# A four-stage graph network: gather numbers from group-ordered rows, and attention's node words in bf16 parts

## The edit

1. Attention. The node's score and the running shift, two fp32 words for each node, reach the edges by the product `to_edges`. They are now each cut into three bf16 parts (`words6`; the score's parts are made once a pass in `er3` and `er4`, the shift's by two VectorE subtractions an item), the matrix `OHT_A` is bf16 with four buffers where it had two, the product has 6 columns of bf16 where it had 2 of fp32, and a VectorE reduction adds the three parts up on the edge side. TensorE's wait before it is for that reduction where it was for the last of three later operations.
2. Pass 0. The gather numbers are made from `packed` read in the order of groups: one transfer of 32 rows a partition and three VectorE operations a chunk (`sources`), where there were six smaller operations and 16 transfers of two words a partition. The unpacking runs two chunks ahead, where it ran five.
3. The first table is stored from `ACC`, where the rows are made, without the copy to `Y`.
4. The second row of the schedule, the first group of each item, is gone.

The diff, cut to its core:

```diff
-AHEAD = 5
+AHEAD = 2
...
-                             Y[:, :, :].rearrange("p t c -> p (t c)")).then_inc(table_stored, 16)
+                             (Y if n else ACC)[:, :, :].rearrange("p t c -> p (t c)")).then_inc(table_stored, 16)
...
-                        sp.wait_ge(src_in, i * (16 * BODY) + 16 * BODY)
+                        sp.wait_ge(src_made, i + 1)
...
-                    move(pair[:, r, 0:1], small["er"][:, bass.ds(t, 1)]).then_inc(b_done, 1)
+                    move(words6[:, r, 0:4], er4[:, bass.ds(t, 1), :].rearrange("p a k -> p (a k)")).then_inc(b_done, 1)
...
                 def shift(g, r, u):
-                    last, first = pair[:, (r - 1) % 8, 1:2], RESw[:, u + LAG:u + LAG + 1]
+                    last, first = words6[:, (r - 1) % 8, 4:5], RESw[:, u + LAG:u + LAG + 1]
+                    now, rest = words6[:, r, 4:5], words6[:, r, 5:6]
                     v.wait_ge(a_done, g * 3 + (3 * kb + 3))
-                    need(v, shift_ready, g + kb)
+                    need(v, last_made, g + kb)
                     need(v, dm_done, g + (kb - 6))
-                    v.scalar_tensor_tensor(pair[:, r, 1:2], last, first, sr["a2"][:, r:r + 1],
-                                           ALU.max, ALU.min).then_inc(shift_ready, 1)
+                    v.scalar_tensor_tensor(now, last, first, sr["a2"][:, r:r + 1], ALU.max, ALU.min).then_inc(last_made, 1)
+                    yield
+                    v.wait_ge(last_made, g + (kb + 1))
+                    v.tensor_tensor(rest, now, upper(now), ALU.subtract).then_inc(split_made, 1)
+                    yield
+                    v.wait_ge(split_made, g + (kb + 1))
+                    v.tensor_tensor(words6[:, r, 6:7], rest, upper(rest), ALU.subtract).then_inc(shift_ready, 1)
+                    yield
 
                 def exponents(g, r):
 
-                    e0 = g * 2 + 2 * kb
-                    nodes_of = ps_e[r % 2][:, 0:2 * CA].rearrange("p (s k) -> p k s", k=2)
+                    e0 = g * 3 + 3 * kb
                     v.wait_ge(of_edge, g + (kb + 1))
-                    v.tensor_tensor(u_[:, r, :], EL[:, r, :], nodes_of[:, 0, :], ALU.add).then_inc(e_done, 1)
+                    v.tensor_reduce(both[:, r % 2, :, :], ps_e[r % 2][:, 0:6 * CA].rearrange("p (s n k) -> p s n k", n=2, k=3),
+                                    AX.X, ALU.add).then_inc(e_done, 1)
                     yield
                     v.wait_ge(e_done, e0 + 1)
+                    v.tensor_tensor(u_[:, r, :], EL[:, r, :], both[:, r % 2, :, 0], ALU.add).then_inc(e_done, 1)
+                    yield
+                    v.wait_ge(e_done, e0 + 2)
                     v.scalar_tensor_tensor(w_[:, r, :], u_[:, r, :], slope, u_[:, r, :],
                                            ALU.mult, ALU.max).then_inc(e_done, 1)
                     yield
                     need(v, p_ready, g + (kb - 7))
-                    v.wait_ge(e_done, e0 + 2)
-                    v.tensor_tensor(arg_[:, r, :], w_[:, r, :], nodes_of[:, 1, :], ALU.add).then_inc(arg_ready, 1)
+                    v.wait_ge(e_done, e0 + 3)
+                    v.tensor_tensor(arg_[:, r, :], w_[:, r, :], both[:, r % 2, :, 1], ALU.add).then_inc(arg_ready, 1)
...
                     edges = exponents(g - 3, (u - 3) % 8) if live(3) else iter(())
+                    running = shift(g - 2, (u - 2) % 8, u - 2) if live(2) else iter(())
                     if live(0):
                         own_scores(g, u, u % 8, words)
                         one_hot(g, u, u % 4)
...
                     next(edges, None)
-                    if live(2):
-                        shift(g - 2, (u - 2) % 8, u - 2)
+                    next(running, None)
+                    next(edges, None)
+                    next(running, None)
                     if live(5):
                         add_up(g - 5, (u - 5) % 8, words[u - 5 + LAG] >> 9)
+                    next(running, None)
...
+            v.tensor_copy(small["c"][:, :], small["r"][:, :]).then_inc(table_made, 1)
...
-                    own.count(v.scalar_tensor_tensor(local, tile_of, -float(P), local, ALU.mult, ALU.add))
-                    own.count(v.tensor_scalar(itmp[:, 1, :], buf[:, :, SRC_AT].bitcast(I32), 7, None,
-                                              ALU.logical_shift_right))
-                    own.count(v.tensor_scalar(itmp[:, 0, :], buf[:, :, SRC_AT].bitcast(I32), P - 1, None,
-                                              ALU.bitwise_and))
-                    own.wait()
-                    v.scalar_tensor_tensor(SRCI[:, at], itmp[:, 0, :], float(TP), itmp[:, 1, :],
-                                           ALU.mult, ALU.add).then_inc(unpacked, 1)
+                    v.scalar_tensor_tensor(local, tile_of, -float(P), local, ALU.mult, ALU.add).then_inc(unpacked, 1)
+
+            def sources(j):
+
+                v.wait_ge(group_in, j * 16 + 16)
+                need(v, src_made, j)
+                words = group_rows[:, :, SRC_AT].bitcast(I32)
+                own.count(v.tensor_scalar(itmp[:, 0, :], words, P - 1, None, ALU.bitwise_and))
+                own.count(v.tensor_scalar(itmp[:, 1, :], words, 7, None, ALU.logical_shift_right))
+                own.wait()
+                v.scalar_tensor_tensor(SRC[:, ds(j * (2 * BODY), 2 * BODY)], itmp[:, 0, :], float(TP), itmp[:, 1, :],
+                                       ALU.mult, ALU.add).then_inc(src_made, 1)
...
-                    v.tensor_copy(Y[:, :, 0:D], ACC[:, :, 0:D]).then_inc(table_made, 1)
                     for j in range(1, AHEAD):
+                        sources(j)
                         unpack(j)
                 v.wait_ge(table_made, layer + 1)
-                three_parts([table_parts[:, :, k, :] for k in range(3)], Y[:, :, 0:D], sums_of)
+                if layer:
+                    three_parts([table_parts[:, :, k, :] for k in range(3)], Y[:, :, 0:D], sums_of)
+                else:
+                    three_parts([table_parts[:, :, k, :] for k in range(3)], ACC[:, :, 0:D], Y[:, :, 0:D])
+                    v.wait_ge(table_stored, 16)
...
+                er3_k = [er3[:, :, k] for k in range(3)]
+                three_parts(er3_k, nodes(small["er"]), nodes(small["a"]))
+                own.wait()
+                own.count(v.tensor_copy(er4[:, :, 1:4], er3[:, :, :]))
+                own.count(v.tensor_copy(er4[:, :, 0], nodes(small["er"])))
...
-                    need(a, of_edge, g + (kb - 1))
-                    a.activation(OHT_A[:, r % 2, :, :], ps_m[r % 2][:, :].rearrange("p (s c) -> p s c", s=CA),
+                    need(a, of_edge, g + (kb - 3))
+                    a.activation(OHT_A[:, r % 4, :, :], ps_m[r % 2][:, :].rearrange("p (s c) -> p s c", s=CA),
...
-                def to_groups(i):
-                    first = items_of(a, FIRST_OF, i, 0, 2 * NG - 2)
-                    need(a, src_in, i * (16 * BODY))
-                    for q in range(BODY):
-                        a.dma_start(SRC[:, ds(i * (2 * BODY) + 2 * q, 2)],
-                                    SRCI[:, bass.ds(first[q], 2)]).then_inc(src_in, 16)
+                def fetch_groups(j):
+                    need(a, src_made, j)
+                    a.dma_start(group_rows, packed[:, ds(j * (2 * BODY), 2 * BODY), :]).then_inc(group_in, 16)
 
                 for h in range(2):
                     a.wait_ge(scattered[h], KC // (2 * SLAB) * 16 * SLAB)
+                fetch_groups(0)
                 a.wait_ge(first_rows, 1)
                 fetch(0)
                 for j in range(AHEAD + 1):
+                    fetch_groups(j + 1) if j < AHEAD else None
                     store_e8(j)
                     if j < AHEAD:
                         fetch(j + 1)
-                    if j == RING - 1:
-                        to_groups(0)
-                a.wait_ge(unpacked, 2 * AHEAD + 1)
-                to_groups(1)
                 code_made(0, 0)
 
-                def each(i, fetching):
+                def each(i, sources):
                     a.wait_ge(unpacked, (i + AHEAD) * 2 + 3)
-                    if fetching:
-                        fetch(i + AHEAD + 1)
-                    to_groups(i + 2)
+                    if sources:
+                        fetch_groups(i + AHEAD + 1)
+                    fetch(i + AHEAD + 1)
                     code_made(0, i + 1)
-                    if fetching:
-                        store_e8(i + AHEAD + 1)
+                    store_e8(i + AHEAD + 1)
 
                 each(0, True)
-                with a.Fori(1, ITER - AHEAD - 1) as i:
+                with a.Fori(1, NCH - AHEAD - 1) as i:
                     each(i, True)
-                each(ITER - AHEAD - 1, False)
-                for i in range(ITER - AHEAD, NCH):
-                    to_groups_now = i + 2 <= NCH
-                    if to_groups_now:
-                        to_groups(i + 2)
-                    code_made(0, i + 1)
```

(108 more changed lines are left out.)

3 lines of the change are left out of this document (1 added, 2 removed).

## What the kernel has to compute

```python
h = relu(layernorm(x))
# 1: three hyperbolic layers; each gathers the source's row, weighs it and sums by destination
msgs = edge_weight[:, None] * ht[src]
agg = segment_sum(msgs, dst)
# 2 and 4: attention
e = leaky_relu(er[dst] + el)            # el: score of the source (2: and of the edge's attributes)
ex = exp(e - segment_max(e, dst)[dst])
alpha = ex / segment_sum(ex, dst)[dst]
out = segment_sum(alpha[:, None] * z[src], dst) + bias
# 3: a two-layer network on [x[src], x[dst], edge_attr], summed by destination
```

## The kernel as it stood

| what | before |
|---|---|
| median of 3 runs | 19602.33 us |
| profiled execution, its own time | 19598.32 us |
| span of the profile | 19596.5 us |
| TensorE matmul busy | 10957.2 us (56%) |
| TensorE weight load busy | 10044.4 us (51%) |
| GpSimd busy | 10134.0 us (52%) |
| VectorE busy | 9375.7 us (48%) |
| ScalarE busy | 4275.6 us (22%) |
| mean granted TensorE clock | 0.702 |

### Profiler output for the unedited kernel

The page is one execution under the profiler, slowest core; times in us unless marked ns, Lnnn a source line. Parts: engine busy times, 40 slices in busy tenths (PEclk is TensorE's granted clock), DMA queues, the critical chain, the costliest instruction groups (busy, mean ns, idle before and its releaser), DMA issues. The chain is left out here.

```text
span 19596.5 us, 350673 instructions
## 1 busy us (share of the span) xinstructions
PE 10957.2 (56%) x80168; PEld 10044.4 (51%) x80169; DVE 9375.7 (48%) x37878; ACT 4275.6 (22%) x12450; POOL 10134.0 (52%) x10294
## 2 busy tenths in 40 slices
PE   0000026666656666566665777777555555667778
PEld 0000025555555555566664666666445444566668
DVE  5432224444555555554444444446555556344445
ACT  0000000000000000000001444444444443344445
POOL 3567745555355555355554555551444442555552
PEclk9999957787777787788886555555666666555555
DMA  0000012222111111111111111110111110111110
GB/s 19 19 22 24 24 31 32 31 32 32 19 36 28 29 28 28 22 21 20 20 20 18 20 20 20 20 20 10 19 20 20 20 20 16 21 20 20 20 20 11
DMA packets 973491, 436.40 MB, mean 22 GB/s; under 512 B 731616, under 2 KB 819808, under 8 KB 972419
## 3 DMA queue, kind: packets, MB, share of 16 engines
q0 software_dynamic: 329280, 316.62, 10.5%
q10 hardware_dynamic: 520512, 70.69, 2.1%
q1 hardware_dynamic: 123522, 47.30, 1.0%
HBM read 382.81 MB, written 44.50 MB: 22 GB/s over the span
## 5 line engine op out<-in xcount | busy, mean ns | idle before, releaser
L561 POOL DMA_INDIRECT area<-table,idx x8722 | 8531.5, 978 | 8143.3 <-issue 2365.4
L1868 PE MATMUL bank<-area,OHT 128*128 128x192 bf16 x14700 | 2154.2, 278 | 1870.5 <-DVE OHT L904 1540.5
L1868 PEld LDWEIGHTS bank<-area,OHT 128*128 128x128 bf16 x14700 | 1480.8, 116 | 2046.2 <-DVE OHT L904 1647.8
L1846 PE MATMUL bank<-area,OH 128*128 x9984 | 1880.7, 320 | 740.5 <-issue 266.3
L1846 PEld LDWEIGHTS bank<-area,OH 128*128 128x128 f32 x9984 | 1664.5, 236 | 950.6 <-issue 934.9
L539 POOL DMA_INDIRECT packed<-area,slab_pos x1568 | 1602.3, 1022 | 1007.9 <-DMA slab_pos<-area 507.1
L1944 PE MATMUL bank<-ZR,OH 128*128 128x65 f32 x7040 | 1704.6, 421 | 722.5 <-DVE ZR L1180 629.9
L1868 PE MATMUL bank<-area,V 128*128 128x192 bf16 x14112 | 2071.2, 276 | 43.4 <-issue 40.1
L974 DVE TENSOR_TENSOR ACC<-ACC,bank 128x64 f32 x2496 | 552.3, 221 | 3211.5 <-PE bank L1846 1697.1
L1936 PEld LDWEIGHTS bank<-pair,OHT 128*128 128x128 f32 x7040 | 1589.3, 331 | 945.7 <-issue 497.1
L1944 PEld LDWEIGHTS bank<-ZR,OH 128*128 128x128 f32 x7040 | 1591.3, 331 | 818.7 <-issue 584.0
(11 more groups left out here) (318 smaller groups left out, 17053.3 us busy)
## 6 DMA issues: line engine op xcount, KB each, us to landing
area<-table,idx POOLq DMA_INDIRECT x8722
area<-packed ACTq DMA_DIRECT2D x440, 64.0 KB
area<-packed ACTq DMA_DIRECT2D x832, 32.0 KB
area<-in_payload SPq DMA_DIRECT2D x98, 256.0 KB
packed<-area,slab_pos POOLq DMA_INDIRECT x1568
SRC<-area ACTq DMA_DIRECT2D x800, 1.0 KB
table<-area SPq DMA_DIRECT2D x6, 1690.0 KB, 5.4
idx<-SRC SPq DMA_DIRECT2D x588, 8.0 KB
```

What stands on the lines that cost most here:

```text
L561: pool.indirect_dma_start(out=(GA if kind == ATT else G)[:, slot * 2 * BODY + 2 * q + c, :], out_offset=None, in_=table, in_offset=bass.In ...
L1846: o = pe.matmul(ps_a[r % 2][:, 0:w], OH[:, q, c, :], parts[c], start=c == 0, stop=c == 1)
L1868: o = pe.matmul(ps_rows[c // 2][:, c % 2 * 3 * D:(c % 2 + 1) * 3 * D], tile_hot(tile)[:, c * P:(c + 1) * P], table_parts[:, tile, :, :].re ...
```

## Forecast, written ahead of the run

The prediction took TensorE's work to bound the attention passes. It summed 970 us there and 70 us elsewhere to 1040 us saved, less a little for extra set-up, giving 18580 us, between 18200 and 19100 us.

## On the chip

Change in run time: +0.39%.

The changed kernel takes 19678.38 us (median of 8 runs, 19672.36 to 19691.57) against 19603.14 us for the kernel before beside it (8 runs). The ratio is 1.0039, with a 95% interval of 1.0028 to 1.0050: 75 us slower, where 1020 us less were forecast. The profiled execution has a span of 19651.4 us and a mean granted TensorE clock of 0.701; before it was 19596.5 us and 0.702.

The account below looks back on a forecast made before the run.

Parts of the forecast that it names:

- TensorE's work is the longest serial part between the waits: Attention passes: no engine is full, but TensorE, busiest at 4.8 us of 6.7 us an item, holds the longest serial work.
- 1.2 us of TensorE freed an item, 1.1 us of it gained, 970 us: Attention's product to the edges: 1.2 us an item freed, 1.1 us taken off since part turns into waits; 880 items, 970 us.
- GpSimd sets a floor not reached: Attention passes: four gathers of 0.98 us and their issue need near 5 us an item, a floor not reached.
- The way named for a slower end: Attention: if DVE's chain sets the step, 0.55 us is added an item, about 19970 us; slower given 0.04.
- The first chunk starts some 60 us sooner: Before pass 0: with gather numbers made directly, the gathers and the first chunk start some 60 us sooner.
- Perhaps 10 us: Within pass 0: fewer DVE operations and transfers bring perhaps 10 us.

## Review

### Why the prediction was wrong

**Main cause.** In the attention passes GpSimd's gathers, not TensorE's work, set the step: while runs of them are issued, the other engines learn late that TensorE is done, 6.1 us late in the mean for 466 of 860 recorded handovers (semaphore counts that TensorE raises behind its transposes) of the changed kernel. With every second gather left out, the old kernel's two attention passes fell from 5800 to 4057 us and the changed kernel's from 5947 to 3452 us, so that the change gained 605 us; with all gathers in place the same relief of TensorE gained nothing. With all gathers kept but issued 32 in a row, the changed kernel took 20754.61 us. What is left of the change in attention is what it adds, above all DVE's work. Without that (and without a looser wait and four columns of the product, which were not tried apart) the kernel took 19548.87 us, 0.9965 of the time of before. So the addition cost some 145 us and the rest of the change gave back some 70 us, which makes the measured +75 us, ratio 1.0039.

Point by point:

- "TensorE's work is the longest serial part between the waits": this step failed. The windows gave TensorE 4.8 of 6.7 us an item and I took the largest share for the limit. It was idle for 1.9 us of each item, and in 2000 us of the old kernel's attention ScalarE waited 381 us and DVE 342 us, in one line each, for results of TensorE with "remote" as the end, that is for nothing that the profile could name. With half of the gathers the old kernel's TensorE was busy 98% of the time and an item took 4.6 us: that is what a TensorE limit looks like here.
- "1.2 us of TensorE freed an item, 1.1 us of it gained, 970 us": the freeing was right and even larger (1.77 to 0.28 us an item for the product), the gain was nil. The bf16 product with the top parts alone, without the added DVE work, left the attention passes at 5822 us against 5812 with the fp32 product.
- "GpSimd sets a floor not reached": the floor of some 5 us an item was read as if GpSimd only had to keep up. It did keep up: in a stretch of 2000 us of the old kernel it waited 501 us for DVE's product to free a slot. Its cost is not its own time but what its gathers do to the handovers from TensorE.
- The way named for a slower end, that DVE's chain sets the step and 0.5 us is added to each item (440 us less 70), had the right part and too large a size. DVE's busy time rose by 0.23 us an item, not 0.55, since the three small operations overlap with their neighbours, and the passes grew by 147 us / 880 = 0.17 us an item. DVE's chain is not the limit by itself either: with half of the gathers the changed kernel, with all of its added DVE work, needed 3.9 us an item.
- "The first chunk starts some 60 us sooner": right, 77.5 us. But part of it did not last. With the attention part put back to fp32 the kernel took 0.9972 of the time of before, 55 us less (24 to 84).
- "Perhaps 10 us" gained within pass 0: not borne out. In the changed kernel's profile it was 5 us shorter; in the profiles of the five other kernels with the same code there, it was 11 to 22 us longer.

### What to carry to other kernels

A wait for an engine whose instructions had ended long before, or one that ends in "remote", is a finding: look at what a third engine does in that time before an engine's busy time is called the limit. Where GpSimd gathers beside a pipeline that hands results from TensorE to other engines at every step, test the gathers first: leave half of them out and see whether the step falls. In this kernel spreading them in fours was 5% faster than 32 in a row, shortening TensorE's work was worth nothing while they stood, and fewer gathers were worth 1742 us in the old kernel's two attention passes. What is added to DVE between two handovers was largely paid for: 147 us for 198 us of added busy time.

### What the runs showed of the hardware

- The other engines learn late that TensorE is done while GpSimd issues many indirect transfers, by their number and not their bytes: 9.64 us of idle time ahead of a DVE reader in the changed kernel, 27.77 us where 32 gathers ran in a row, and nearly none with half of them (30.4 us over both passes). Only TensorE's semaphore counts are late: in the attention passes of the changed kernel more than half of those behind the transposes, and none of DVE's or ScalarE's.
- The same waits stand beside the scatters before pass 0, though no run leaves the scatters out. Timeline of the kernel before, ScalarE's reading of a product of four node tiles; GpSimd's last scatter ended at 2610.7 us (2751.11 less the idle time of 140.42):

```profile
2415.38 0.38 ACT L1543 ACTIVATE ACC<-bank 128x256 f32<-128x256 f32 x1 [10.12 <-remote]
...
2437.78 0.38 ACT L1543 ACTIVATE ACC<-bank 128x256 f32<-128x256 f32 x1 [10.12 <-remote]
...
2616.73 0.38 ACT L1543 ACTIVATE ACC<-bank 128x256 f32<-128x256 f32 x1 [9.42 <-remote]
...
2634.93 0.38 ACT L1543 ACTIVATE ACC<-bank 128x256 f32<-128x256 f32 x1 [7.32 <-remote]
...
2637.76 0.38 ACT L1543 ACTIVATE ACC<-bank 128x256 f32<-128x256 f32 x1 [2.10 <-remote]
```

  While scatters run, one reading follows another by 22.4 us. The step that ends at 2634.93 us still takes 18.2 us, although it lies wholly behind the last scatter; only then does the next reading follow by 2.8 us. So the delay outlasts the recorded transfers here by 24 us. What is held, TensorE's reads, its writes or only its semaphore counts, is not settled: no run here parts them. The Trainium skill's page "SBUF — State Buffer", section "Who interferes with whom", says that DMA never contends with a compute engine and that GpSimd shares a port with DVE alone. By that, neither gathers nor scatters should hold TensorE up at its ports; the runs with half of the gathers and with gathers in blocks show that gathers delay its handovers all the same, by whatever path. If only the counts are late, the page, which is on SBUF's ports, is not contradicted.
- The granted clock stayed at 0.50 (1.2 GHz) in both attention passes of every run, also with half of the gathers in the old kernel, where TensorE was busy for 1992.24 of 2028.70 us. The Trainium skill's page "TensorE: Matmul & The Clock Gate", section "What's actually happening", says that activity releases the half rate; here the engine was busy for 98% of the time, with fp32 and bf16 products mixed, and the rate stayed.
